# PSUM in two slots of 24 pairs with a quarter kept for transposed fields, in place of four shared slots of 16 pairs

## What was changed

The products get two slots of three banks (24 pairs), and the two banks that are left hold the transposed fields alone, with semaphores of their own. A tile is now filled in 21 fills, the last of 16 pairs, in place of 31. Of a slot's three banks the first two are multiplied alternately, then the third follows. VectorE waits for a whole slot of three banks. The places in the order at which a part is transposed are given in fills of 24 pairs. The stores, the ring, the loads and the placement of W stay as they are.

```diff
@@ -10,10 +10,15 @@
 ROWS = 128
 TILES = BATCH // ROWS
 BANK_PAIRS = 512 // D
+SLOT_BANKS = 3
+SLOTS = 2
+TURN_BANKS = 2
+SLOT_PAIRS = SLOT_BANKS * BANK_PAIRS
+TILE_FILLS = -(-PAIRS // SLOT_PAIRS)
+
 FILL = 2 * BANK_PAIRS
 FILLS = PAIRS // FILL
-PIECE = FILL * D // 2
-SLOTS = 4
+PIECE = BANK_PAIRS * D
 STORES = 4
 CHUNK = PAIRS // STORES
 RING = 3
@@ -25,29 +30,50 @@
 
 
 X_PARTS = ((0, 16), (16, 32))
-FIRST_TILE_PART_AFTER = 3
-NEXT_PART_AFTER = 23
-OWN_PART_AFTER = 4
+FIRST_TILE_PART_AFTER = 2
+NEXT_PART_AFTER = 15
+OWN_PART_AFTER = 3
 
 
 def fills_in_order():
 
-
-    order = [("turn", 0, X_PARTS[0])]
+    order = [("turn", 0, 0)]
     for t in range(TILES):
-        for n in range(FILLS):
+        for n in range(TILE_FILLS):
             order.append(("products", t, n))
             if n == (OWN_PART_AFTER if t else FIRST_TILE_PART_AFTER):
-                order.append(("turn", t, X_PARTS[1]))
+                order.append(("turn", t, 1))
             if t + 1 < TILES and n == NEXT_PART_AFTER:
-                order.append(("turn", t + 1, X_PARTS[0]))
+                order.append(("turn", t + 1, 0))
     return order
 
 
 ORDER = fills_in_order()
-PLACE = {fill: n for n, fill in enumerate(ORDER)}
 
 assert FILLS * FILL == PAIRS and CHUNK * STORES == PAIRS
+assert SLOTS * SLOT_BANKS + TURN_BANKS == 8
+
+
+def fill_pairs(fill):
+
+    return fill * SLOT_PAIRS, min((fill + 1) * SLOT_PAIRS, PAIRS)
+
+
+def fill_banks(fill):
+    lo, hi = fill_pairs(fill)
+    return list(range(lo // BANK_PAIRS, hi // BANK_PAIRS))
+
+
+def place_of(tile, fill):
+
+    n = tile * TILE_FILLS + fill
+    return n % SLOTS, n // SLOTS
+
+
+def banks_filled(tile, fill):
+
+    n = tile * TILE_FILLS + fill
+    return sum(len(fill_banks(m % TILE_FILLS)) for m in range(n % SLOTS, n + 1, SLOTS))
 
 
 def first_pair(i):
@@ -78,10 +104,9 @@
     return out
 
 
-def parts_for(tile, fill):
-
-    last_field = LEFT[(fill + 1) * FILL - 1]
-    return [PLACE["turn", tile, part] for part in X_PARTS if part[0] <= last_field]
+def turns_for(tile, fill):
+
+    return 2 * tile + (2 if LEFT[fill_pairs(fill)[1] - 1] >= X_PARTS[1][0] else 1)
 
 
 def entry(field, half):
@@ -112,7 +137,8 @@
         x_sb = sbuf("x_sb", [ROWS, X_BUFS, F * D], fp32)
         ring = sbuf("ring", [ROWS, RING * CHUNK * D], fp32)
         ident = sbuf("ident", [ROWS, ROWS], fp32)
-        psum = ctx.enter_context(nc.psum_tensor("psum", [ROWS, SLOTS, FILL * D], fp32))
+        psum = ctx.enter_context(nc.psum_tensor("psum", [ROWS, SLOTS, SLOT_PAIRS * D], fp32))
+        turned = ctx.enter_context(nc.psum_tensor("turned", [ROWS, X_PARTS[0][1] // 2, ROWS], fp32))
 
         def sem(name):
             return ctx.enter_context(nc.semaphore(name))
@@ -125,6 +151,8 @@
 
         filled = [sem(f"filled{s}") for s in range(SLOTS)]
         freed = [sem(f"freed{s}") for s in range(SLOTS)]
+        turn_full = sem("turn_full")
+        turn_freed = sem("turn_freed")
         stored = [sem(f"stored{r}") for r in range(RING)]
         block = ctx.enter_context(nc.Block())
 
@@ -132,7 +160,7 @@
             return ring[:, place * D:(place + pairs) * D]
 
         def in_psum(slot, lo, hi):
-            at = lo % FILL * D
+            at = lo % SLOT_PAIRS * D
             return psum[:, slot, at:at + (hi - lo) * D]
 
         def right_factors(tile, lo, hi):
@@ -149,9 +177,8 @@
                 sp.dma_start(x_sb[:, tile % X_BUFS, :], x[tile, :, :]).then_inc(x_loaded[tile % X_BUFS], 16)
 
             def store(tile, c):
-                last = ((c + 1) * CHUNK - 1) // FILL
-                by_vector = PLACE["products", tile, last]
-                sp.wait_ge(freed[by_vector % SLOTS], by_vector // SLOTS + 1)
+                slot, before = place_of(tile, ((c + 1) * CHUNK - 1) // SLOT_PAIRS)
+                sp.wait_ge(freed[slot], before + 1)
                 r = (tile * STORES + c) % RING
                 sp.dma_start(y[tile, c, :, :], in_ring(r * CHUNK, CHUNK)).then_inc(stored[r], 16)
 
@@ -174,58 +201,60 @@
 
         @block.tensor
         def _(pe):
-            def transposes(slot, buf, part):
+            def transposes(buf, part):
 
                 for at, field in enumerate(range(part[0], part[1], 2)):
-                    turn = nc.tensor.transpose(psum[:, slot, at * ROWS:(at + 1) * ROWS],
-                                               x_sb[:, buf, field * D:(field + 2) * D], ident[:, :])
-
-                turn.then_inc(filled[slot], 2)
+                    turn = nc.tensor.transpose(turned[:, at, :], x_sb[:, buf, field * D:(field + 2) * D], ident[:, :])
+                turn.then_inc(turn_full, 1)
 
             def multiply(slot, fill):
-                halves = [runs(fill * FILL + h * BANK_PAIRS, fill * FILL + (h + 1) * BANK_PAIRS, BANK_PAIRS)
-                          for h in range(2)]
-                for together in zip_longest(*halves):
-                    for h, run in enumerate(together):
-                        if run is None:
-                            continue
-                        lo, hi = run
-                        rows = slice(h * D, (h + 1) * D)
-                        col = (fill * BANK_PAIRS + lo % BANK_PAIRS) * D
-                        product = nc.tensor.matmul(in_psum(slot, lo, hi), x_t[rows, entry(LEFT[lo], h), :],
-                                                   w_sb[rows, col:col + (hi - lo) * D], start=True, stop=True)
-                        if hi % BANK_PAIRS == 0:
-                            product.then_inc(filled[slot], 1)
-
-            seen = [0] * SLOTS
-
-            def wait_for_freed(slot, times):
-                if times > seen[slot]:
-                    seen[slot] = times
-                    pe.wait_ge(freed[slot], times)
-
+                banks = [(b % 2, runs(b * BANK_PAIRS, (b + 1) * BANK_PAIRS, BANK_PAIRS)) for b in fill_banks(fill)]
+
+                for pair in (banks[:2], banks[2:]):
+                    for together in zip_longest(*(bank for _, bank in pair)):
+                        for (h, _), run in zip(pair, together):
+                            if run is None:
+                                continue
+                            lo, hi = run
+                            rows = slice(h * D, (h + 1) * D)
+                            col = (lo // FILL * BANK_PAIRS + lo % BANK_PAIRS) * D
+                            product = nc.tensor.matmul(in_psum(slot, lo, hi), x_t[rows, entry(LEFT[lo], h), :],
+                                                       w_sb[rows, col:col + (hi - lo) * D], start=True, stop=True)
+                            if hi % BANK_PAIRS == 0:
+                                product.then_inc(filled[slot], 1)
+
+            turns_seen = 0
+
+            def wait_for_turns(times):
+                nonlocal turns_seen
+                if times > turns_seen:
+                    turns_seen = times
+                    pe.wait_ge(turn_freed, times)
+
+            w_groups_seen = 0
             pe.wait_ge(ident_ready, 1)
-            for n, (kind, tile, which) in enumerate(ORDER):
-                slot = n % SLOTS
-                wait_for_freed(slot, n // SLOTS)
+            for kind, tile, which in ORDER:
                 if kind == "products":
-                    if tile == 0 and which in W_GROUPS:
-                        pe.wait_ge(w_loaded[W_GROUPS.index(which)], 16)
-                    for part in parts_for(tile, which):
-                        wait_for_freed(part % SLOTS, part // SLOTS + 1)
+                    slot, before = place_of(tile, which)
+                    if before > 0:
+                        pe.wait_ge(freed[slot], before)
+                    while (w_groups_seen < len(w_loaded)
+                           and W_GROUPS[w_groups_seen] * FILL < fill_pairs(which)[1]):
+                        pe.wait_ge(w_loaded[w_groups_seen], 16)
+                        w_groups_seen += 1
+                    wait_for_turns(turns_for(tile, which))
                     multiply(slot, which)
                 else:
-                    if tile == 0 and which[0] == 0:
+                    wait_for_turns(2 * tile + which)
+                    if tile == 0 and which == 0:
                         pe.wait_ge(x_head_loaded, 16)
-                    elif tile == 0 or which[0] == 0:
+                    elif tile == 0 or which == 0:
                         pe.wait_ge(x_loaded[tile % X_BUFS], 16 * (tile // X_BUFS + 1))
-                    transposes(slot, tile % X_BUFS, which)
-
-        def wait_for_fill(engine, n):
-            engine.wait_ge(filled[n % SLOTS], 2 * (n // SLOTS + 1))
+                    transposes(tile % X_BUFS, X_PARTS[which])
 
         def wait_for_ring(engine, tile, fill, waited):
-            for c in range(fill * FILL // CHUNK, ((fill + 1) * FILL - 1) // CHUNK + 1):
+            first, end = fill_pairs(fill)
+            for c in range(first // CHUNK, (end - 1) // CHUNK + 1):
                 use, r = divmod(tile * STORES + c, RING)
```

(45 more changed lines are left out.)

## The program it belongs to

```python
idx_i, idx_j = np.triu_indices(F, k=1)       # F = 32, D = 64, P = 496
vi = inputs[:, idx_i, :]                     # inputs: (2048, 32, 64)
vj = inputs[:, idx_j, :]
vidots = jnp.einsum('bpd,pde->bpe', vi, W)   # W: (496, 64, 64)
return vidots * vj
```

## Baseline

| | before |
|---|---|
| median of 3 runs | 683.03 us (682.97 to 683.04) |
| profiled execution, its time | 683.09 us |
| profiled execution, its span | 681.3 us |
| TensorE matmul busy | 582.5 us (85%), 3136 instructions |
| VectorE busy | 598.3 us (88%), 992 instructions |
| ScalarE busy | 98.0 us (14%), 97 instructions |
| DMA | 285.43 MB, mean 419 GB/s |
| mean granted clock of TensorE | 0.959 |

### Profiler output for the unedited kernel

One profiled execution on the slowest core, in us unless ns is written; L12 is line 12 of the kernel. 1 busy time (PEld: TensorE's weight loads), 2 busy tenths in 40 slices (PEclk: granted clock), 3 DMA queues, 4 the chain that ended last, 5 costly groups with the idle time before them and its releaser, 6 DMA issues.

```text
span 681.3 us, 7571 instructions
## 1 busy us (share of the span) xinstructions
PE 582.5 (85%) x3136; PEld 325.7 (48%) x3136; DVE 598.3 (88%) x992; ACT 98.0 (14%) x97; POOL 0.7 (0%) x6
## 2 busy tenths in 40 slices
PE   4979999799887999799996999969998699899960
PEld 3555554545446454364543645445454545445430
DVE  2989999699988999799997999979999799999990
ACT  2111110111110111110111102011110111103000
POOL 0000000000000000000000000000000000000000
PEclk9989999799997999989998999989999899999995
DMA  8999999999999999999999999999999999999995
GB/s 342 435 431 433 428 434 432 423 440 428 429 425 434 429 439 413 427 432 426 436 392 434 434 426 427 395 422 440 422 428 390 439 425 420 422 420 424 415 425 242
DMA packets 12850, 285.43 MB, mean 419 GB/s; under 512 B 1424, under 2 KB 1424, under 8 KB 1936
## 3 DMA queue, kind: packets, MB, share of 16 engines
q1 hardware_dynamic: 12816, 284.96, 98.4%
HBM read 24.90 MB, written 260.05 MB: 418 GB/s over the span
## 4 chain that ended last, share of the span: by engine, by line
DMA 64%; DVE 27%; PE 5%; issue 1%; ACT 0%; DVEq 0%
DMA y<-ring 63%; DVE ring L261 27%; PE psum L195 5%; DMA x_sb<-x 1%; PE psum L180 0%; ACT x_t L245 0%; ACT x_t L243 0%; ACT x_t L244 0%; DVEq L232 0%; DVEq L97 0%
## 5 line engine op out<-in xcount | busy, mean ns | idle before, releaser
L261 DVE TENSOR_TENSOR ring<-psum,x_sb 128x256 f32<-128x256 f32 (+14 forms) x992 | 598.3, 685 | 64.5 <-DMA y<-ring 47.5
L195 PE MATMUL psum<-w_sb,x_t 64*128 64x512 f32 (+7 forms) x2880 | 546.8, 499 | 68.9 <-DVE ring L261 53.5
L195 PEld LDWEIGHTS psum<-w_sb,x_t 64*128 64x128 f32 x2880 | 297.6, 192 | 300.5 <-DVE ring L261 237.7
L243 ACT COPY x_t<-psum 128x1024 f32<-128x1024 f32 x32 | 32.4, 1012 | 531.0 <-PE psum L180 531.0
L180 PEld LDWEIGHTS psum<-ident,x_sb 128*128 128x128 f32 x256 | 28.1, 143 | 32.5 <-DVE ring L261 26.8
L180 PE MATMUL psum<-ident,x_sb 128*128 128x128 f32 x256 | 35.8, 284 | 7.4 <-DMA x_sb<-x 5.4
L244 ACT COPY x_t<-psum 64x1024 f32<-64x1024 f32 x32 | 32.3, 1008 | 0.4
L245 ACT COPY x_t<-psum 64x1024 f32<-64x1024 f32 x32 | 32.1, 1003 | 0.4
L243 ACT ACT_TABLE_LOAD x1 | 1.3, 1283 | 0.7 <-PEq L283 0.7
L269 POOL TENSOR_SCALAR_AFFINE_SELECT ident<-ident 128x128 f32<-128x128 f32 x1 | 0.3, 292 | 0.2 <-POOL ident L267 0.2
L267 POOL MEMSET ident<- 128x128 f32 x1 | 0.2, 204 | 0.3 <-POOLq L283 0.3
## 6 DMA issues: line engine op xcount, KB each, us to landing
y<-ring SPq DMA_DIRECT2D x64, 3968.0 KB, 18.0
x_sb<-x SPq DMA_DIRECT2D x15, 1024.0 KB, 22.1
w_sb<-w SPq DMA_DIRECT2D x4, 1024.0 KB, 12.4
w_sb<-w SPq DMA_DIRECT2D x2, 1280.0 KB, 18.9
w_sb<-w SPq DMA_DIRECT2D x1, 768.0 KB, 7.7
x_sb<-x SPq DMA_DIRECT2D x1, 544.0 KB, 4.5
w_sb<-w SPq DMA_DIRECT2D x1, 512.0 KB, 5.6
x_sb<-x SPq DMA_DIRECT2D x1, 480.0 KB, 6.3
```

Of the source, the lines that this page charges most:

```text
L195: product = nc.tensor.matmul(in_psum(slot, lo, hi), x_t[rows, entry(LEFT[lo], h), :], w_sb[rows, col:col + (hi - lo) * D], start=True, sto ...
L243: nc.scalar.copy(x_t[:, same, :], turned)
L261: last = nc.vector.tensor_tensor(in_ring(at + lo - first, hi - lo), in_psum(n % SLOTS, lo, hi), right_factors(tile, lo, hi), ALU.mult)
```

## Timing with the edit

New time over old: 1.0433, so slower.

The kernel after the change takes 712.76 us (712.52 to 712.95, 4 runs) against 683.03 us before. The ratio is 1.0433, with a 95% interval of 1.0419 to 1.0446. The profiled execution took 712.7 us with a span of 710.9 us, 29.6 us more than before.

A forecast was written before the change was run, and what follows sets the result against it. The prediction took the pipeline, at 2.0 to 2.1 us per fill against 2.06 us, to become as slow as the stores. With 0.4 to 0.5 us per tile showing, some 7 us, it gave 690 us, range 678 to 708.

The forecast's parts named there:

- That the stores set the pace before, and VectorE's wait of 47.5 us for them was slack: Kernel before: DMA sets the pace, y stores 63% of the chain; VectorE's 47.5 us wait is not on the path.
- The sum for a slot's round: Two slots: 2.0 us TensorE fill, 1.85 us VectorE, 0.1 us hand-over, giving one fill per 1.98 us.
- The third bank was put at 0.9 us: TensorE's fill: two banks together take about 1.1 us, the third without partner 0.9 us, so about 2.0 us.
- The transposes: TensorE, twice per tile at 1.09 us: no longer hidden behind two more waiting slots, adding up to 0.1 us per fill.
- what the round was compared with: Whole pipeline: 2.0 to 2.1 us per fill after, against 2.06 us now, from 681.3 us over 331 fills.
- 0.4 to 0.5 us per tile: Slowdown expected to show in each tile once the pipeline is as slow as the stores, some 7 us in all.
- That fewer instructions save VectorE 11 us: VectorE: some 160 of 992 instructions fewer, at some 68 ns each, about 11 us, off the path.
- The way to the other side: TensorE pairs third bank with next slot's first, VectorE's saved 11 us keep the ring full: 680 us; faster had 0.25.

## Review

### Why the prediction was wrong

The forecast was 690 us with a range of 678 to 708, slower by 7 us. The kernel takes 712.8 us, slower by 29.7 us. The direction and the mechanism held, a round of two slots that becomes slower than the stores. The size did not, since the new pace was compared with a wrong figure for the old one.

**The main cause.** With two slots of three banks, each released only as a whole, TensorE and VectorE take turns: 2.00 us to fill, 1.83 us to empty and 0.06 us to hand over make 3.89 us for two fills, 1.95 us each. The 20.67 fills of a tile (496 pairs by 24) are 40.3 us, and two transposed parts at 1.02 us each make 42.3 us. The tile measures 42.86 us, from one start of a transposed part to the next start of the same part; the 0.5 us between were not followed up. The stores need 41.13 us per tile and set the pace before. The difference of 1.73 us times 16 tiles is 27.7 us of the 29.6 us by which the profiled span grew. With the first two banks of a slot released as soon as VectorE was done with them, and TensorE waiting for them apart from the third, the time was 687.0 us: 25.7 us of the loss went with the release of whole slots. With the same six banks cut into three slots of two it was 683.4 us, as before the change.

**That the stores set the pace before, and VectorE's wait of 47.5 us for them was slack.** Right. The changed kernel has the stores nowhere in its chain, and the DMA rate fell from 419 to 401 GB/s with the bytes unchanged.

**The sum for a slot's round.** Right: I had 2.0 us for TensorE, 1.85 us for VectorE and 0.1 us for the hand-over, thus 1.98 us per fill; the chain shows 2.00 + 1.83 + 0.06 us and 1.95 us. One thing in it was luck. If TensorE needed the full 2.0 us for every fill, no fill could take 1.98 us. It comes out because the next fill's weights load from 0.28 us before the end of a slot's third bank, so that two fills take TensorE 3.71 us of a round of 3.89 us. The sum did not look at that. The third bank was put at 0.9 us for want of a partner. With its matmuls left out TensorE's part was 1.13 us in place of 2.00, so it costs 0.87 us; with the second bank's left out, as many, it stayed at 2.00 us in the stretch read at the full clock. This is what the Trainium skill, page "TensorE: Matmul & The Clock Gate", Part 3 (The mechanism), states of tiles of the array: matmuls on different groups of rows run at the same time. The trace agrees, with 1.13 us for two banks on different halves and 2.00 us for two on one half.

**The transposes.** Right: I had up to 0.1 us per fill for the transposes, no longer hidden with two slots, and they are 1.02 us twice per tile on the chain, 2.04 / 20.67 = 0.10 us per fill. Without them after the first tile the time was 690.5 us, 22.3 us less than in the changed kernel. This and the early release are not to be added up: either brings the tile near the floor that the stores set.

**The step that failed: what the round was compared with.** I set 2.0 to 2.1 us per fill against 2.06 us now, and took that from the whole span, 681.3 us over 331 fills. The span also holds the start, where no products flow yet, and the last store at the end. The pace inside the kernel was 82.26 us per two tiles, thus 41.13 / 20.67 = 1.99 us per fill; 16 x 41.13 = 658.1 us, and the other 23.2 us of the span are start and end and do not grow with the time of a fill. My own terms, 1.98 us and 0.1 us for the transposes, are 2.08 us, and the changed kernel has 42.86 / 20.67 = 2.07 us. Against 1.99 us that is 0.09 us, times 331 fills 30 us, near to the 29.7 us measured. Even the middle of 2.0 to 2.1 us would have given 0.06 us per fill, 20 us and some 703 us. Against 2.06 us it seemed a tie, and I then put 0.4 to 0.5 us per tile, a number with no row behind it; the tile grew by 1.73 us. The range was built around it and ended at 708 us.

**That fewer instructions save VectorE 11 us.** Wrong in the changed kernel, where it has 816 instructions in place of 992 and the busy time is 600.3 us after 598.3. With the third bank's matmuls left out VectorE has the same 816 instructions and was 588.2 us busy, 10 us less than before, and there it waits for stores (47.1 us) more than for TensorE (23.8 us). It was put down as off the path, so it moved nothing in the sum. Where the 12 us between 588.2 and 600.3 us come from was not tested.

**The way to the other side.** I gave 680 us if TensorE paired the third bank with the next slot's first. The next slot has to be free by then. In the changed kernel it comes free only some 0.3 us before the third bank ends, so of that bank's 0.87 us little is paired. With the first two banks of a slot released early the pairing took place: TensorE needed 1.83 us per fill, without a gap over ten fills, where the changed kernel has 1.95 us. Even so the time was 687.0 us and not 680. Three slots of two banks, with the same quarter kept for transposed fields, gave 683.4 us, which also shows that the quarter is not what cost.

The Trainium skill, page "TensorEngine Tiling (Array Packing)", section PSUM Bottleneck, warns that tiling makes TensorE faster but not the emptying of PSUM. Here the trace shows half of that case: VectorE needs its 1.83 us whether or not matmuls are paired, but the time was lost because TensorE's 2.00 us did not run beside them in the same slot.

### What to carry to other kernels

With two buffers between a producer and a consumer, each waiting for the whole buffer, the time per buffer is at least half of the sum of both times and the hand-over (here 3.89 / 2 = 1.95 us), and at least what each engine needs for a buffer when it works without a gap; the longest of these is the pace. Three smaller buffers (683.4 us) or an earlier release of a part (687.0 us) took away all or most of the loss here. When a new pace is compared with an old one, take the old one from the repeating pattern in the middle (here 1.99 us per fill) and not from span over count (2.06 us): with a difference of 0.07 us in 331 fills the choice decides the forecast. Where matmuls use half of the rows, count the banks on each half: a slot with an odd number took the time of the busier half here (2.00 us for three banks and for two on one half, 1.13 us for two on different halves), unless the next slot was free in time to pair with it.

### What the runs showed of the hardware

Leaving out matmuls made the kernel slower. Without the second bank's matmuls of a slot, so that nearly all that was left in a slot ran on one half of the rows at a time, the granted clock of TensorE fell from 1.00 (2.4 GHz) to 0.50 (1.2 GHz) at about 70 us and stayed there for most of the run, 0.569 on average; the time was 992.6 us. In the chain TensorE's part of a slot was 2.00 us at the full clock and 4.01 us at the lower one. The clock fell although TensorE's matmuls had been busy 4.00 and 3.10 us of the 4 us stretches ahead of it, and it stayed at 0.50 with 4.00 of 4 us busy. The kernels with all matmuls, with both halves in use, had mean clocks of 0.95 to 0.99. The Trainium skill, page "TensorE: Matmul & The Clock Gate", Part 1, says that the clock goes by how busy TensorE has been; by the busy time in the profile this trace does not agree. What lowered the clock was not isolated, and it is one run.

Without the third bank's matmuls, as many as were left out there, TensorE was only 67% busy but with both halves in use, and the mean clock was 0.944, also in one run. So a run that takes matmuls out has to be read with the granted clock at hand, and from stretches at the full level.
